# Three in fourteen one-hot comparisons of a degree histogram moved from VectorE to GpSimd

### What is the reference?

```python
h = relu(layernorm(x))
deg = segment_sum(ones, dst) + 1            # loops included; 25,000 destinations
dinv = rsqrt(deg)
for W, b in ((W1, b1), (W2, b2), (W3, b3)):
    h = segment_sum((h @ W)[src] * (dinv[src] * dinv[dst])[:, None], dst) + b
x = x + h
# then a sparse layer with weights edge_weight at (src, dst), both under 256:
x = x + relu(layernorm(x)) @ zeros(256, 256).at[src, dst].set(edge_weight)
```

### Which lines change?

In groups 2 to 13, GpSimd makes both comparisons of the chunks in ring slots 5, 9 and 13, so 36 of the 196 chunks; VectorE makes the rest. A semaphore tells GpSimd that the digits are there (`s_digits`), and another tells TensorE that GpSimd's comparisons are done (`oh_pool`). In GpSimd's program the loop stands ahead of the 16 early feature gathers, which so far were issued at 9.69 to 34 us.

```diff
+        BY_POOL = (5, 9, 13)
+
+        def by_pool(c):
+            return c // RING >= 2 and c % RING in BY_POOL
+
+        def made_before(c, pool_too):
+            return sum(by_pool(b) == pool_too for b in range(c + 1))
...
             node_bound = pool.to_reg(NP_ - 1)
+
+            pool.wait_ge(s_digits, 1)
+            for c in range(HT):
+                if by_pool(c):
+                    pool.wait_ge(oh_used, c + 1)
+                    pool.tensor_scalar(ohi[:, c % RING, :], iota[:, 0:HALF], hilof[:, 0, c:c + 1], None, ALU.is_equal)\
+                        .then_inc(oh_pool, 1)
+                    pool.tensor_scalar(olo[:, c % RING, :], iota[:, 0:2 * P], hilof[:, 1, c:c + 1], None, ALU.is_equal)\
+                        .then_inc(oh_pool, 1)
             pool.wait_ge(s_idx, 80)
...
             link(v.tensor_tensor(hilof[:, 1, :], digits[:, 2, :], digits[:, 3, :], ALU.add))
+            dve.sem_inc(s_digits, 1)
             dve.wait_ge(s_const, 3)
...
                 for c in range(RING * g, RING * (g + 1)):
-                    onehots(c)
+                    if not by_pool(c):
+                        onehots(c)
...
             def histogram(c):
-                pe.wait_ge(oh_ready, c + 1)
+                if by_pool(c):
+                    pe.wait_ge(oh_pool, 2 * made_before(c, True))
+                else:
+                    pe.wait_ge(oh_ready, made_before(c, False))
```

More of the change, by code:

```diff
@@ L208, in gnn @@
         oh_used = sem("oh_used")
+        oh_pool = sem("oh_pool")
         s_wt = sem("s_wt")
@@ L216, in gnn @@
         s_flags = sem("s_flags")
+        s_digits = sem("s_digits")
         s_rank = sem("s_rank")
```

### What does the profiler show before the change?

How to read it: one execution, slowest core, us unless ns; L and a number is a source line. 1 busy time by engine, 2 the same in 40 slices (tenths; PEclk the granted TensorE clock), 3 DMA queues, 4 the chain that set the end, 5 groups by cost and what they waited for, 6 DMA issues and landing times. The chain is left out here.

```text
span 1949.2 us, 32315 instructions
## 1 busy us (share of the span) xinstructions
PE 1696.4 (87%) x8432; PEld 1332.0 (68%) x8534; DVE 1597.0 (82%) x6301; ACT 1083.4 (56%) x2576; POOL 1165.4 (60%) x1224
## 2 busy tenths in 40 slices
PE   8887889898988989899888888988988888888886
PEld 3556777777777777777666666767766667676764
DVE  9999999999999999999888888888756556565564
ACT  1326888888888888888655555555622222222221
POOL 5005777777777777775244444444257777777775
PEclk9998999999999999999999999999999999999998
DMA  5236999999999999999799999999866666666663
GB/s 150 90 96 214 330 335 347 320 333 344 336 328 336 343 331 329 330 342 333 251 332 315 327 323 329 327 324 320 273 201 201 197 192 203 195 199 200 192 205 116
DMA packets 214443, 525.82 MB, mean 270 GB/s; under 512 B 40920, under 2 KB 42353, under 8 KB 214134
## 3 DMA queue, kind: packets, MB, share of 16 engines
q1 hardware_dynamic: 145174, 369.40, 54.0%
q0 software_dynamic: 54400, 128.11, 23.3%
q10 hardware_dynamic: 14688, 26.23, 3.8%
HBM read 291.96 MB, written 235.28 MB: 270 GB/s over the span
## 5 line engine op out<-in xcount | busy, mean ns | idle before, releaser
L1137 PE MATMUL bank<-W,hT 128*128 128x256 f32 x3136 | 743.4, 380 | 6.5 <-ACT hT L992 1.1
L1137 PEld LDWEIGHTS bank<-W,hT 128*128 128x128 f32 x3136 | 598.0, 191 | 85.6 <-issue 0.3
L512 POOL DMA_INDIRECT msg<-states,idx_slots x400 | 384.9, 962 | 366.7 <-PE bank L1153 204.3
L512 POOL DMA_INDIRECT xe<-in_x,idx_ends_sb x400 | 384.3, 961 | 124.7 <-issue 117.3
L983 ACT ACTIVATE xn<-xin,nb,rs 128x256 f32<-128x256 f32 x784 | 406.5, 589 | 85.3 <-DVE nb L707 82.7
L967 ACT ACTIVATE msg<-bank 1x258 f32<-1x258 f32 x597 | 220.7, 370 | 396.4 <-DMA msg<-states,idx_slots 210.0
L1153 PE MATMUL bank<-msg,S 128*128 128x258 f32 x1200 | 378.9, 398 | 52.7 <-issue 46.2
L512 POOL DMA_INDIRECT tgs<-node_table,idx_tab x200 | 189.8, 949 | 208.6 <-DMA node_table<-tab 120.0
L1153 PEld LDWEIGHTS bank<-msg,S 128*128 128x128 f32 x1200 | 203.1, 191 | 137.4 <-issue 118.3
L615 DVE TENSOR_TENSOR osb<-bank,xin 128x512 f32<-128x512 f32 x392 | 269.8, 688 | 11.6 <-PE bank L1137 9.3
L627 DVE BATCH_NORM_STATS2 st<-xin 128x6 f32<-128x256 f32 x784 | 274.1, 412 | 3.2 <-DMA xin<-in_x 2.9
(11 more groups left out here) (154 smaller groups left out, 1920.6 us busy)
## 6 DMA issues: line engine op xcount, KB each, us to landing
xin<-in_x SPq DMA_DIRECT2D x196, 512.0 KB, 6.0
out<-osb SPq DMA_DIRECT2D x196, 512.0 KB
states<-vout SPq DMA_DIRECT2D x200, 258.0 KB, 5.0
rows<-states SPq DMA_DIRECT2D x200, 258.0 KB
states<-msg SPq DMA_DIRECT2D x100, 258.0 KB, 7.3
own_x<-xe ACTq DMA_DIRECT2D x100, 256.0 KB
xe<-own_x SPq DMA_DIRECT2D x100, 256.0 KB, 3.5
xe<-in_x,idx_ends_sb POOLq DMA_INDIRECT x400
```

The source lines that it names most:

```text
L512: pool.indirect_dma_start(out=to, out_offset=None, in_=table, in_offset=bass.IndirectOffsetOnAxis(ap=index, axis=0), bounds_check=bound, o ...
L1137: last = t.matmul(mm[k][:, j * D:(j + 1) * D], hT[:, d % 2, k, o:o + P], W123[:, c, :], start=False, stop=j == 1 and c == DC - 1)
```

### What were the times without the change?

| what | before |
|---|---|
| median of three runs | 1952.22 us (1950.98 to 1953.8) |
| the profiled execution: time, span | 1950.87 us, 1949.2 us |
| whole span, busy: PE, DVE, ACT, POOL | 87%, 82%, 56%, 60% |
| 64.50 to 134.40 us (seven of the lead groups): PE, DVE, POOL busy | 69.53, 67.97, 0.00 us |
| 134.40 to 154.50 us (histogram to table): PE, DVE, POOL busy | 5.60, 18.33, 0.03 us |
| first gather from the node table | starts at 154.47 us, after an idle time of GpSimd of 120.00 us that the table's transfer ended |
| a gather of features on GpSimd, mean of all 400 | 961 ns |
| setup on GpSimd: memset 128x512 bf16, affine select 128x128 f32 | 0.52, 0.29 us |

### What did the forecast say?

The prediction took VectorE to set the pace in the histogram, with TensorE next. At most 10.5 us won gives 1941.7; some 4 us lost to GpSimd's comparisons gives 1945.5 us, between 1940.5 and 1960.

### Faster or slower?

The edit hardly moved the run time (+0.24%).

| | before | after |
|---|---|---|
| median of 15 runs each, measured together | 1950.98 us (1948.54 to 1954.86) | 1955.69 us (1953.18 to 1958.66) |
| ratio, 95% interval | | 1.0024 (1.0016 to 1.0032): slower by 3.1 to 6.2 us |
| the profiled execution: time, span | 1950.87, 1949.2 us | 1956.21, 1954.5 us |

What follows compares the result with a forecast made beforehand.

Steps and rivals of the forecast that it cites:

- some 4 us that GpSimd's pairs would cost: Histogram: most of GpSimd's comparisons slip into VectorE's tile work and cost some 4 us of the gain.
- That VectorE sets the pace: Histogram: VectorE starts a chunk's pair of comparisons every 0.43 us; TensorE's weight loads wait 0.31 us for each.
- what is won ahead of the table reaches the end: From histogram to node table and first edge gather at 154.47 us: time saved ahead of it reaches the end in full.
- The forecast cap: Histogram: 6.7 us from nine groups with a tile, 3.9 us from groups 2 to 4, at most 10.5 us.
- That the gathers could move behind: Early feature gathers: GpSimd has the time, and its 16 gathers, moved behind, end before the table is there.
- That VectorE keeps its 0.43 us and GpSimd does the waiting: One-hots: beside them a gather took 1.40 us against a mean of 0.96; GpSimd waited, VectorE kept 0.43 us.
- That the pairs would slip into the tile work: Groups with a tile: most of GpSimd's comparisons move into VectorE's tile work, costing part of the gain, some 4 us.
- The way to slower that was named: Twelve groups: GpSimd's comparisons stall VectorE about 1.9 us against 1.29 saved, losing 7 us: 1959.5; slower by over 0.2%: 0.30.

### Why was the prediction wrong?

The forecast was 1945.5 us, made up of at most 10.5 us won by taking 36 pairs off VectorE, less some 4 us that GpSimd's pairs would cost. Measured was 1955.69 us against 1950.98, 4.7 us slower.

**The main cause.** A pair of comparisons on GpSimd costs VectorE more waiting than the pair would cost it as work. With GpSimd making its 36 pairs on top of all of VectorE's own, the first gather from the node table came 18.46 us later: 0.51 us per pair. VectorE makes a pair in 0.43 us. The change trades the one for the other, 36 x 0.08 = 2.9 us to the bad, and the table was 2.64 us late. The kernel with the pairs on top tells this from TensorE waiting for slow pairs, since there TensorE used none of GpSimd's. This is about half of the loss. Another 1.6 us came in the last pass (below).

**That VectorE sets the pace, and that what is won ahead of the table reaches the end: right, but for about a microsecond.** With the 36 pairs made by nobody the table was 9.60 us earlier and the kernel 8.8 us faster (1942.94 against 1951.78). The forecast cap was 10.5 us, from 0.74 us per tile group before TensorE sets the pace; the group fell from 10.12 to 9.40 us.

**That the gathers could move behind: right.** Moved alone, they changed nothing: 1951.72 against 1951.78 us.

**That VectorE keeps its 0.43 us and GpSimd does the waiting: wrong, and this is the step that failed.** It was read from a gather that took 1.40 us beside the one-hots. But the gather is another instruction than the comparison, and its row says nothing of how a comparison shares with VectorE. Beside comparisons VectorE's 0.28 us operation took 0.60 us, and eleven pairs took 5.45 us instead of 4.70. So the cost that the forecast put at some 4 us was 12.2 us at the table: 9.60 us earlier with the pairs made by nobody, 2.64 us later with GpSimd making them.

The trace of the kernel before already held rows that pointed the other way, at setup, where GpSimd makes an iota (a tile of counting numbers) beside VectorE's second and third pair:

```profile
5.41 1.21 POOL L504 IOTA plain_rows<- 128x200 f32 x1
...
5.52 1.19 DVE L803 TENSOR_SCALAR olo<-iota,hilof 128x256 f16<-128x256 f16 x1
...
5.70 1.10 DVE L802 TENSOR_SCALAR rows<-iota,hilof 128x392 f16<-128x392 f16 x1
...
6.72 0.27 DVE L803 TENSOR_SCALAR olo<-iota,hilof 128x256 f16<-128x256 f16 x1
```

There VectorE waited: a comparison of 0.28 us took 1.19. Nor does GpSimd always give way in a gather: in the kernel with one pair made at the start, five of the early gathers took only 1.08 to 1.09 us, and VectorE's fourteen pairs beside them 6.73 us, against 6.07 in the kernel that has moved these gathers away.

The Trainium skill, page "SBUF — State Buffer", section "SBUF: two separate sides", says that a VectorE operation in a two-port mode and a GpSimd operation exclude each other on a shared pair of ports, and that the loser is blocked for the whole instruction. Whether the comparison runs in such a mode no trace shows. The trace agrees that each engine is held up beside the other, and, beside the iota, that VectorE is held until it ends: the two comparisons ended at 6.71 and 6.80 us, the iota at 6.62. Beside GpSimd's comparisons it doesn't agree on the whole instruction: while one of them ran from 100.45 to 102.16 us, VectorE started six and ended four. VectorE's batch-norm statistics (1.40 us) lost nothing.

**That the pairs would slip into the tile work: wrong.** The estimate was over 1 us a pair on GpSimd. Measured were 1.26 + 0.92 us beside the tile work and, in the same tile groups, 1.71 + 1.09 beside one-hots. Three pairs are 6.5 us and more of a 10.06 us group whose tile work is 4.1 us, so they had to overlap the one-hots, and in groups 2 to 5, which have no tile ahead, they overlapped little else. Those four groups lost 2.6 us; the tile groups 8 to 12 won 0.06 to 0.09 us each.

The Trainium skill, page "GPSIMD Engine Reference", section "4.1 Engine selection", calls GpSimd roughly line-rate for one input, in its row on elementwise add, multiply and maximum, and advises VectorE for them all the same. A comparison isn't in that row, and here it was far from it: the pair took 2.18 us on GpSimd against 0.43 on VectorE.

**The way to slower that was named, GpSimd holding VectorE up, is what happened, but at another size.** It put 1.9 us of waiting against 1.29 us in each of twelve groups, 7 us in all. Measured were 1.22 against 1.28 us in the tile groups, and the loss was in the groups ahead of them. It had a chance of 0.30.

**Not seen at all: the last pass.** With one pair of comparisons made by GpSimd at the start, the scatters to the output, 1.4 ms later, took 10 ns longer (median 1017 against 1007 ns); all four kernels with such comparisons show the longer scatters, and none of the three without. GpSimd issues 200 scatters there, and scatters and gathers follow each other with gaps of 0.3 us of issue, so 200 x 10 ns = 2 us is an estimate of the cost. In the changed kernel the pass took 507.7 us against 506.2. With one pair alone the kernel took 1953.89 us against 1951.34, of which 1.3 us was there at the table. Why a scatter gets longer is open. GpSimd's memsets, affine selects and iota at setup stand in all seven kernels, so they alone don't bring it about; no run tried other instructions.

**What stays open.** The difference grew by 0.67 us in the first edge step, from its first gather to that of the second. In that stretch the granted clock was lower (busy times by engine, PE first; the clock, as a share of 2.4 GHz, is the figure behind the last bracket). The kernel after:

```profile
157.11:174.87 17.76, 15.83 (x75) 13.10 (x75) 14.51 (x58) 11.02 (x25) 7.54 (x8) 0.88 0.64 198
```

The kernel before had 0.92 there. By the trace's clock record TensorE stood at 1.2 GHz from 147.6 to 161.3 us, 4.2 us beyond the first gather; before, from 143.6 to 157.3 us, 2.8 us beyond it. In the kernel after TensorE was busy for 5.2 of the 10.9 us from the copy of the histogram (136.71) to the fall, and for 0.45 of the 9.5 us from there to the first gather. No run was made for this, but all seven traces fall in line: the longer the clock stays at 1.2 GHz beyond the first gather, the longer this edge step takes, from 16.87 us (2.2 us beyond it, the kernel with one pair) to 18.23 us (5.2 us, the pairs on top). The kernel in which GpSimd makes no pair and VectorE only 160 is among the long ones (4.7 us, 18.05 us), so GpSimd's comparisons are not needed for it. Some 0.7 us more up to the last pass lies within what the other traces show there, 0.2 us less to 1.7 us more than before.

### What carries over to other kernels?

Work moved off the limiting engine is no gain if the helper slows that engine down: run the helper's work on top, with nothing taken away, and the delay per piece is the price to set against what the piece costs now. Here that was 0.51 against 0.43 us. The run in which nobody does the work gives the most that can be won, 9.60 us at the table and 8.8 us at the end. The two must not simply be added: 18.46 - 9.60 = 8.9 us later is not the 2.64 us that came, because TensorE sets the pace when nobody makes the pairs and the rest of the freed time is lost. While VectorE sets the pace, as it does here with the helper at work, the two prices per piece are what to compare. The price holds for the work that the helper runs beside: 0.56 us ahead of the first tile, 0.48 us among the tiles.

### What was not expected of the hardware?

- A pair of f16 comparisons (128x392 and 128x256) takes 1.26 + 0.92 us on GpSimd, five times VectorE's 0.43 us. From the two lengths, 0.34 us for 136 columns, a column costs an estimated 2.5 ns.
- Two engines that both make such comparisons slow each other: 0.28 to 0.60 us on VectorE, 1.26 to 1.71 us on GpSimd. Statistics (1.40 us) and an addition from PSUM (0.68 us) beside the same GpSimd instruction keep their length. Beside GpSimd's iota of 1.21 us a comparison of VectorE took 1.19 us.
- In the four kernels in which GpSimd made comparisons, from one pair to 36, its scatters of the last pass had a median of 1015 to 1017 ns, in the three without 1004 to 1007; the gathers in the same pass kept their mean (980 to 984 ns in all seven profiles).
